# Fine gate weights by kind of detail: twelve transfers and nine dots of 512 columns in place of four and three of 1536

### Which function is being tuned?

```python
for _ in range(3):
    cur, h, v, d = _dwt2(cur)
    details.append((h, v, d))
aw = sigmoid(cur.reshape(B, -1) @ Wa + ba)
rec = cur * aw[:, :, None]
for (h, v, d), (Wd, bd) in zip(reversed(details), det_params):
    flat = jnp.stack([h, v, d], axis=1).reshape(B, -1)
    w = softmax(flat @ Wd + bd, axis=-1)          # three logits for each image
    rec = _idwt2(rec, h * w[:, 0, None, None], v * w[:, 1, None, None], d * w[:, 2, None, None])
h = rec
h = h + attn(layernorm(h), W_in, conv_w, conv_b, W_x, W_dt, b_dt, A_log, D, W_out)
h = h + ffn(layernorm(h), w1, b1, w2, b2)         # quantised, gelu
```

### What does the change do?

The fine weights are loaded by kind of detail: for each kind one transfer per image (12 in all, 6 on each queue), with a semaphore for each kind. For set 0 each of the three fine dots becomes three of 512 columns, one for each kind, in the order kind, then logit. Their sums land in nine columns: the first kind's in the place of before, the other two in six new columns of `acc10`. TensorE's matmul with the block of ones for these logits becomes three, accumulated in PSUM. The centring of the coarse logits and the gains stand between the groups of three, as they stood between the dots.

```diff
-        acc10 = cut(NLOG)
+        acc10 = cut(NLOG + 6)
...
+        def load_fine(queue, k, b):
+            n = 3 * WD[0][1] * WD[0][2]
+            queue.dma_start(WD[0][0][b * RB:(b + 1) * RB, k * n:(k + 1) * n],
+                            wd3.rearrange("(k g n) o -> g k (n o)", k=3, g=RB)[:, k]).then_inc(fine_loaded[k], 16)
...
-            for b in (0, 1):
-                load_detail(sp, 0, wd3, b)
+            for k in range(3):
+                for b in (0, 1):
+                    load_fine(sp, k, b)
...
-                nc.tensor.matmul(bank(OB)[:, 3 * a:3 * b], lhsT=ones_blk[:, :], rhs=acc10[:, 3 * a:3 * b],
-                                 start=True, stop=True).then_inc(logits_summed, 1)
+                parts = [acc10[:, 3 * a:3 * b]]
+                if n == 1:
+                    parts += [acc10[:, NLOG:NLOG + 3], acc10[:, NLOG + 3:NLOG + 6]]
+                for i, part in enumerate(parts):
+                    last = nc.tensor.matmul(bank(OB)[:, 3 * a:3 * b], lhsT=ones_blk[:, :], rhs=part,
+                                            start=i == 0, stop=i == len(parts) - 1)
+                last.then_inc(logits_summed, 1)
...
-            for b in (2, 3):
-                load_detail(act, 0, wd3, b)
+            for k in range(3):
+                for b in (2, 3):
+                    load_fine(act, k, b)
...
-            def dot(s, l, o, final=0):
+            def dot(s, l, o, final=0, part=None):
...
-                if s == 0 and o == 0:
+                if part is not None:
+                    dve.wait_ge(fine_loaded[part], IMG * 16)
+                elif s == 0 and o == 0:
                     dve.wait_ge(wd_loaded[l] if l < 3 else wa_loaded, IMG * 16)
...
+                if part is not None:
+                    c, wo, m = c[:, part * n:(part + 1) * n], wo[:, part * n:(part + 1) * n], n
+                    at = NLOG + 3 * (part - 1) + o if part else at
...
-            dot(0, 0, 0)
+            for o in range(3):
+                dot(0, 0, o, part=0)
             dve.wait_ge(par_loaded, 16)
             centre_logits(0, 0, 3)
             step(V.tensor_scalar(dneg, par[:, P_D:P_D + MT], -1.0, None, MUL))
-            dot(0, 0, 1)
+            for o in range(3):
+                dot(0, 0, o, part=1)
             gains(0, 0, 3)
-            dot(0, 0, 2, final=2)
+            for o in range(3):
+                dot(0, 0, o, part=2, final=2 * (o == 2))
```

More of the change, by code:

```diff
@@ L82, in build @@
         one_row = sb("one_row", P)
-        small = sb("small", 240)
+        small = sb("small", 248)
         ps = ctx.enter_context(nc.psum_tensor("ps", [P, 8 * BANK], fp32))
@@ L164, in build @@
         wd_loaded = [sem(f"wd_loaded{l}") for l in range(3)]
+        fine_loaded = [sem(f"fine_loaded{k}") for k in range(3)]
         par_loaded = sem("par_loaded")
```

### What did one profiled run look like?

The page is one execution under the profiler, slowest core; times in us unless marked ns, Lnnn a source line. Parts: engine busy times, 40 slices in busy tenths (PEclk is TensorE's granted clock), DMA queues, the critical chain, the costliest instruction groups (busy, mean ns, idle before and its releaser), DMA issues.

```text
span 286.0 us, 2386 instructions
## 1 busy us (share of the span) xinstructions
PE 220.8 (77%) x734; PEld 118.5 (41%) x736; DVE 249.3 (87%) x475; ACT 136.5 (48%) x146; POOL 79.9 (28%) x65
## 2 busy tenths in 40 slices
PE   0000395998999999988999999998669848953985
PEld 0000242554444445433444474464558733412664
DVE  5995999989988799999999999529995887998995
ACT  1000011636554787653832944185057237994950
POOL 0000003000056509410372132902340200004993
PEclk9999999799999999999999999999959966995799
DMA  7999910000030060010010101100000000000133
GB/s 243 245 212 297 369 54 0 0 0 3 0 73 0 0 184 2 0 37 0 0 37 1 37 2 37 37 0 1 0 2 0 1 0 0 2 0 0 61 122 112
DMA packets 8220, 15.54 MB, mean 54 GB/s; under 512 B 1520, under 2 KB 3824, under 8 KB 8208
## 3 DMA queue, kind: packets, MB, share of 16 engines
q1 hardware_dynamic: 7344, 14.05, 16.7%
q10 hardware_dynamic: 864, 1.34, 2.3%
HBM read 11.20 MB, written 2.10 MB: 46 GB/s over the span
## 4 chain that ended last, share of the span: by engine, by line
PE 43%; DVE 37%; issue 7%; DMA 7%; ACT 4%; SPq 2%; DVEq 0%; ACTq 0%
PE ps L433 18%; PE ps L423 10%; PE ps L451 7%; DMA wave<-in_wd 7%; DVE small L1160 6%; DVE arena L987 4%; DVE arena L1003 3%; DVE arena L1008 2%; DVE arena L999 2%; DVE arena L1000 2%; DVE arena L1011 2%; PE ps L604 2%; DVE wave L1183 2%; DVE img L1175 2%; PE ps L410 2%
## 5 line engine op out<-in xcount | busy, mean ns | idle before, releaser
L423 PE MATMUL ps<-xnT,winT 128*128 128x512 f32 x128 | 57.8, 597 | 3.0 <-DVE arena L987 3.0
L433 PE MATMUL ps<-arena,fold 128*128 128x512 f32 x128 | 56.1, 592 | 0.0
L348 POOL TENSOR_TENSOR wave<-arena 128x512 f32<-128x512 f32 x16 | 22.9, 1430 | 54.8 <-DVE arena L1011 35.5
L423 PEld LDWEIGHTS ps<-xnT,winT 128*128 128x128 f32 x128 | 23.8, 190 | 34.5 <-issue 26.8
L987 DVE SCALAR_TENSOR_TENSOR arena<-ps,par,arena 128x510 f32<-128x510 f32 (+2 forms) x48 | 35.1, 744 | 2.6 <-ACT arena L661 1.3
L336 POOL TENSOR_TENSOR arena<-arena,gates 128x512 f32<-128x512 f32 x16 | 23.3, 1486 | 48.5 <-DMA gates<-gate_row 32.9
L433 PEld LDWEIGHTS ps<-arena,fold 128*128 128x128 f32 x128 | 24.2, 190 | 30.1 <-issue 30.1
L451 PE MATMUL ps<-woutT,wave 128*128 128x256 f32 x128 | 30.5, 400 | 5.3 <-DVE small L1039 5.3
L451 PEld LDWEIGHTS ps<-woutT,wave 128*128 128x128 f32 x128 | 25.6, 202 | 9.9 <-issue 6.2
L399 PE MATMUL ps<-small,ones_blk 128*128 128x9 f32 (+2 forms) x6 | 1.5, 330 | 32.4 <-DVE lh L885 32.4
L324 POOL TENSOR_TENSOR small<-small 128x4 f32<-128x4 f32 x8 | 8.7, 1084 | 62.0 <-DVE small L954 61.9
(11 more groups left out here) (113 smaller groups left out, 335.9 us busy)
## 6 DMA issues: line engine op xcount, KB each, us to landing
img<-in_x SPq DMA_DIRECT2D x4, 512.0 KB, 5.5
gates<-gate_row SPq DMA_DIRECT2D x16, 128.0 KB, 2.3
out<-img SPq DMA_DIRECT2D x7, 256.0 KB, 2.1
wave<-in_wd ACTq DMA_DIRECT2D x2, 576.0 KB, 13.4
wave<-in_wd SPq DMA_DIRECT2D x2, 576.0 KB, 16.1
arena<-in_w_x SPq DMA_DIRECT2D x1, 1024.0 KB, 21.4
arena<-in_w_dt_t SPq DMA_DIRECT2D x1, 1024.0 KB, 23.6
winT<-in_w_in_t SPq DMA_DIRECT2D x1, 1024.0 KB, 26.4
```

What stands on the lines that cost most here:

```text
L348: pool.tensor_tensor(out=yo, in0=rec[g % 2][:, cm].rearrange("p (b g r) -> p b g r", b=2, r=ROWS), in1=silz[:, cm].rearrange("p (b g r) -> ...
L423: last = nc.tensor.matmul(bank(X0 + m % 2 if part == 0 else DZ[m]), lhsT=winT[:, c:c + P], rhs=xnT[:, k * NTOK + g * GRP:k * NTOK + (g + 1 ...
L433: last = nc.tensor.matmul(out, lhsT=w[:, k * stride + at:k * stride + at + P], rhs=xcv[g % 2][:, k * GRP:(k + 1) * GRP], start=k == 0, sto ...
```

### How long did it take before?

| what | us |
| --- | --- |
| median of 3 runs (lowest, highest) | 288.57 (287.49, 290.1) |
| the profiled execution's own time | 287.92 |
| its span | 286.0 |
| PE busy | 220.8 (77%) |
| DVE busy | 249.3 (87%) |
| ACT busy | 136.5 (48%) |
| POOL busy | 79.9 (28%) |
| mean granted TensorE clock | 0.946 of full speed |

### What was expected?

VectorE was taken to set the pace from 4.8 to 49.1 us; 2.9 us of wait go, 0.4 us of smaller dots come back, net 2.4: 288.6 - 2.4 = 286.2 us, range 284.5 to 288.2.

### Faster or slower?

The kernel now needs 1.3% less time.

| what | before | after |
| --- | --- | --- |
| median, us (lowest, highest) | 288.64 (287.49, 290.1) | 284.84 (284.38, 285.47) |
| the profiled execution's own time | 287.92 | 285.47 |
| its span | 286.0 | 283.4 |
| DVE busy | 249.3 | 249.5 |
| mean granted TensorE clock | 0.946 | 0.957 |

The ratio is 0.9867, with a 95% interval of 0.9818 to 0.9916. The changed kernel was timed a second time, in six executions on another chip: median 285.55 us against 288.72, ratio 0.9881, interval 0.9835 to 0.9927. One of the six (288.24 us) counts as slow, being more than 1.5% above the fastest, so the ratio and its interval leave it out; the median of the other five is 284.86 us.

A forecast was written before the change was run, and what follows sets the result against it.

The forecast's parts named there:

- VectorE no longer waits for the last fine transfer: In front of VectorE's first fine dot: the wait for the last of four fine transfers goes, 2.9 us less.
- The data were there in time: Fine weights moved by kind: first third in place well before 22 us, second before near 25, last asked for near 28.
- strongest way to slower: Twelve smaller transfers run less densely, the last third and W_dt land 6 us later, dots wait again: 289.2 us; slower 0.04.
- The fixed cost of small dots: VectorE's fine dots of set 0: nine of 512 columns take 6.8 us against 6.4 for three, plus 0.4 us.
- The sum on VectorE: At the end of VectorE's fine dots: net 2.4 us earlier.
- What stands behind it: After the dots: all that follows hangs on VectorE's norm, so the 2.4 us gain should reach the end.
- unless: Condition on the gain reaching the kernel's end: unless the granted clock moves with it; no size given.
- absorbed: TensorE's fold products end 3.5 us before the turn needs TensorE, so a microsecond of delay there costs nothing.

### Why was the prediction right, and which of its terms was too small?

**The main cause: VectorE no longer waits for the last fine transfer.** In the kernel before VectorE stood idle for 2.91 us in front of the first fine dot, until all four transfers had landed. In the changed kernel the first dot starts at 22.18 us, with no idle time in front of it, and what comes behind the dots starts 2.30 us earlier, of 3.8 us that were measured in all. Both halves are needed. With the twelve transfers but three long dots the wait was 2.58 us and the ratio to the kernel before 1.0002. With the nine short dots but four transfers the wait was 2.99 us and the ratio 0.9979, with an interval of 0.9952 to 1.0007. Both together: no wait, and a ratio of 0.9867 (0.9818 to 0.9916), and 0.9881 (0.9835 to 0.9927) in a second measurement.

The measured 284.84 us lies 1.4 us below the forecast of 286.2 and near the lower end of its range (284.5 to 288.2). A gain of over 1% had been given a chance of 0.34, and one within 1% a chance of 0.62. That the first measurement came out at 1.3% is probably in part luck with TensorE's clock (see the end of this section).

**The data were there in time: right.** The prediction held that the first third is in place before 22 us, the second before about 25, and the last before about 28. No dot waited. The last of the twelve transfers had landed by 24.0 us, 4.3 us before the first dot of its kind (28.29); in the kernel with the twelve transfers and three long dots, the wait for the last of them ended at 24.61. The twelve transfers were no slower than the four, and W_dt behind them landed at 29.9 us and not at 30.5. The prediction's strongest way to slower, thinner transfers that land 6 us late, had nothing to it.

**The fixed cost of small dots: right.** Forecast 0.4 us; the stretch of the dots grew by 0.47 us in the changed kernel and by 0.48 with the dots alone. The Trainium skill says the same of the direction ("VectorE: DVE Perf Modes", section "The TRN2 errata — SBUF-src ops pay a fixed extra latency per instruction"): what operations that read SBUF take beyond their specified time is a fixed cost for each instruction, and not a constant factor. The traces agree that there is a fixed part, and show that it is small for this operation: steps of 0.585, 0.76 and 2.12 us for 384, 512 and 1536 columns.

**The sum on VectorE: right.** Forecast 2.4 us earlier. VectorE's synthesis started 2.30 us earlier and the turn on TensorE 2.27.

**What stands behind it: too small.** The prediction let the 2.4 us run through to the end and gave the granted clock no term, only an "unless". In the profiled execution the shift grew from 2.27 us at the turn to 3.47 at the gate rows of group 0, and stayed there (3.36 at the last matmul). The 1.2 us between go with TensorE's clock. Before, TensorE stood idle for 3.51 us in front of the turn, and behind it the granted clock was 0.59 and 0.56 (mostly the lower of its two levels, 1.2 GHz) for 4 us; the second eight turns took 1.94 us and the next fold product 4.40. After, it stood idle for 1.76 us, the clock stayed at 1.00 (2.4 GHz), and the same work took 1.06 and 3.60 us.

Why did the idle time shrink, if all of VectorE came earlier? The prediction had the fold products start as the dots end, at about 30.5 us, with a few tenths more for two more small matmuls. They started at 32.00: from the first small matmul to the first fold matmul it was 1.30 us and not 0.45 as before, 0.85 more. And the twelve fold matmuls, which came after 7.7 us of idle time, took 13.1 us against 12.2. In both kernels the early ones took 1061 ns (the very first 1201) and the later ones 592, and in these two traces the change to the quick ones came at about the same time, though TensorE had started 1.45 us earlier. From both traces, fold matmuls only:

```profile
L379 PE MATMUL ps<-arena x4: 593/968/1061, 34.4 to 36.9; 128*128 128x512 f32 x4
...
L379 PE MATMUL ps<-arena x6: 592/592/874, 36.1 to 38.6; 128*128 128x512 f32 x6
```

```profile
L386 PE MATMUL ps<-arena x3: 947/1061/1061, 34.7 to 36.4; 128*128 128x512 f32 x3
...
L386 PE MATMUL ps<-arena x6: 592/592/947, 36.4 to 38.9; 128*128 128x512 f32 x6
```

The first pair is before, the second after; each row has the least, median and greatest length in ns and the times of the first and last start. The matmul in which the change came took 874 ns before (started at 36.1) and 947 after (at 36.4); the first quick one started at 36.9 before and at 37.2 after. So the folds ended only 0.5 us earlier (45.08 against 45.61), the turn 2.3 us earlier, and the idle time between them shrank by 1.75 us. Of this 0.8 us come from the small matmuls, which the change adds. The other 0.9 us are the slower folds, and these are not shown to be the change's doing. In the eight traces of this case the first quick fold matmul started between 36.2 and 39.6 us. Where nothing was left out, the same twelve matmuls took from 12.2 to 13.5 us: 12.5 in the second trace of the changed kernel, and 13.4 in the kernel before with three more matmuls behind them. The prediction called a delay here absorbed. For the order of the work it was, but it shortened the idle time on which the clock may depend.

**How sure this part is.** Two edits changed TensorE's idle time alone. Three more matmuls put into it, in the kernel before, took the fall of the clock away; the first projection came 1.37 us earlier, with a turn that was 0.35 us later. Two matmuls taken out of a fold product, in the changed kernel, opened it again to 3.82 and 3.36 us; the clock fell, and the first projection was 0.9 us later than in the changed kernel in one pair of traces, and 1.3 later in the pair from one chip. So it is shown that filling or opening the idle time went with the clock, and that a fall costs time. Its price can be read from all eight traces, as the time from the first turn to the gate rows of group 0, which is the same work in all:

| where the granted clock was low | kernel | us |
| --- | --- | --- |
| nowhere | changed kernel, first trace | 23.56 |
| nowhere | before, with three more matmuls | 23.49 |
| behind the turn | before | 24.76 |
| behind the turn | the twelve transfers alone | 24.38 |
| behind the turn | changed, two matmuls fewer, second trace | 24.51 |
| behind the turn and at 60 to 64 us | changed, two matmuls fewer, first trace | 24.88 |
| at 62 to 66 us | the nine dots alone | 24.26 |
| at 60 to 64 us | changed kernel, second trace | 24.49 |

Each of the six traces with a fall lost 0.7 to 1.4 us against the two without. But the changed kernel does not escape it for certain: in its second trace the clock held behind the turn and fell a little later, at nearly the same price. In the first measurement all four executions had a mean clock of 0.957 or 0.958; in the second three of six had less.

What this is worth in the median stays open. The kernel before with three more matmuls measured a ratio of 0.9989 (0.9962 to 1.0016). The changed kernel with two matmuls fewer measured 0.9907 twice, against 0.9867 and 0.9881 for the changed kernel: 0.75 to 1.15 us, with intervals that overlap. The work behind the gate rows of group 0, which no edit here touches, took from 208.0 to 210.1 us in the eight traces, a spread as large as the term that is sought. What the change measured beyond VectorE's 2.3 us (3.8 us in all by the medians, 3.4 in the second measurement by the ratio) fits a clock term of 1.2 us, but is not cleanly priced. VectorE's 2.3 us alone would be a ratio of 0.992: just outside the interval of the first measurement, and inside that of the second.

### What carries over to other kernels?

Where an engine waits for the last of several transfers, order the transfers by what the first instruction needs and cut the instructions along the same line. Neither cut alone helped here, and the price was 0.08 us for each of the six additional instructions, against a wait of 2.9 us. When one engine's work moves, look at the idle times of TensorE that open or close by it, and give the clock a term of its own, with a wide range: here 0 to 1.4 us, by the eight traces.

### What had not been expected of the hardware

- The length of one idle time does not say whether the clock falls. It fell behind 2.20 us (the transfers alone) and not behind 2.43 us (the dots alone) or 1.76 and 2.03 us (the changed kernel's two traces). In three traces it fell between 60 and 66 us, behind idle times of 0.66 us at most. The Trainium skill ("TensorE: Matmul & The Clock Gate", section "Why this matters for your kernels") advises to leave no long idle gaps between bursts of matmuls; the falls behind 3.36 to 3.82 us agree, and the one behind 2.20 us shows that gaps well under the 3.5 us of the kernel before are not safe either.
- The same kernel meets a different clock from execution to execution. The changed kernel had means of 0.958, 0.952 and 0.946 on one chip, with 283.91, 286.23 and 286.46 us. The mean clock alone does not give the time, though: of 31 executions of the kernel before on the first chip, nine at 0.951 or 0.952 averaged 289.1 us, fifteen at 0.944 to 0.947 averaged 288.7, and seven at 0.939 or 0.941 averaged 290.4. This suggests that it matters where in the kernel the clock is low; no run here tests it.
- The granted clock in the records is 1.00 from 30 to 36 us, while matmuls that take 592 ns elsewhere take 1061, and start every 0.87 us in place of every 0.43. The Trainium skill ("TensorE: Matmul & The Clock Gate", section "What's actually happening") calls the slow state of TensorE the default, which activity releases. The lengths and the steps agree with it, and the column of the granted clock does not show it there.
- The transfers of this size (192 KB in place of 576 KB) lost nothing by being three times as many: the last landed by 24.0 us in the changed kernel and at 24.6 with the twelve transfers alone, against 24.95 for the last of four.
